# Weighed one-hots made by VectorE alone, and coefficients written expert-major, in a gated attention and product-key layer

### What does this kernel compute?

```python
s1, i1 = jax.lax.top_k(sim1, K)                      # K = 8, of 128 keys
s2, i2 = jax.lax.top_k(sim2, K)
all_scores = (s1[..., :, None] + s2[..., None, :]).reshape(b, t, H, K * K)
all_indices = (i1[..., :, None] * NK + i2[..., None, :]).reshape(b, t, H, K * K)
final_scores, pk_idx = jax.lax.top_k(all_scores, K)
final_indices = jnp.take_along_axis(all_indices, pk_idx, axis=-1)
w_down = e_down[final_indices]
w_up = e_up[final_indices]
hidden = jax.nn.silu(jnp.einsum('btd,bthkd->bthk', x, w_down))
hidden = hidden * jax.nn.relu(final_scores)
out = jnp.einsum('bthk,bthkd->btd', hidden, w_up)
x = x + jnp.tanh(g_ffn[0]) * out
```

### What was edited?

All 12 weighings are issued by VectorE, three for each half of each batch; POOL has none, and its semaphore goes. The coefficient matmuls write their 64 results 8 floats apart, so that a bank holds its 512 values as (a, j, g) and no longer as (g, j, a), where g is the group of tokens and j the token in it. `activations` reads the bank and the hidden values in that order, in which 8 neighbours in memory are 8 groups g.

```diff
-OWN_PARTS = [1, 2]
...
-            def weigh(b):
-
-                for half in range(2):
-                    pool.wait_ge(hot1_made, 2 * b + half + 1)
-                    for part in range(OWN_PARTS[b], 3):
-                        last = weighed(pool, b, half, part)
-                    last.then_inc(pool_hots_ready, 1)
...
-            weigh(0)
-            weigh(1)
...
-                    for part in range(OWN_PARTS[b]):
+                    for part in range(3):
                         last = weighed(v, b, half, part)
                     last.then_inc(hots_ready, 1)
...
-                    h = hs[b][:, :, :].rearrange("p a (j g) -> p g j a", j=4)[:, c * 8:c * 8 + 8]
-                    v.tensor_tensor(h, coef_ps[c].rearrange("p (g j a) -> p g j a", j=4, a=NI1), h, ALU.mult).then_inc(act_ready, 1)
+                    h = hs[b][:, :, :].rearrange("p a (j g) -> p a j g", j=4)[:, :, :, c * 8:c * 8 + 8]
+                    v.tensor_tensor(h, coef_ps[c].rearrange("p (a j g) -> p a j g", j=4, a=NI1), h, ALU.mult).then_inc(act_ready, 1)
...
-                        pe.wait_ge(pool_hots_ready, 2 * b + c // 2 + 1)
                     if b:
                         pe.wait_ge(act_ready, c + 1)
+                    to = coef_ps[c].rearrange("p (a j g) -> p j a g", j=4, a=NI1)
                     for gi in range(8):
                         gg = 8 * c + gi
                         for part in range(3):
-                            last = nc.tensor.matmul(coef_ps[c][:, gi * 64:(gi + 1) * 64], hot2[b][:, :, gg], w_hot1[b][:, part, :, gg],
+                            last = nc.tensor.matmul(to[:, :, :, gi], hot2[b][:, :, gg], w_hot1[b][:, part, :, gg],
                                                     start=(part == 0), stop=(part == 2))
```

More of the change, by code:

```diff
@@ L260, in program @@
         hots_ready = sem("hots_ready")
-        pool_hots_ready = sem("pool_hots_ready")
         h_filled = sem("h_filled")
```

### What did one profiled run look like?

One profiled execution on the slowest core, in us unless ns is written; L12 is line 12 of the kernel. 1 busy time (PEld: TensorE's weight loads), 2 busy tenths in 40 slices (PEclk: granted clock), 3 DMA queues, 4 the chain that ended last, 5 costly groups with the idle time before them and its releaser, 6 DMA issues.

```text
span 130.8 us, 2699 instructions; the slowest of 8 cores (127.8 to 130.8 us)
## 1 busy us (share of the span) xinstructions
PE 108.7 (83%) x1134; PEld 92.3 (71%) x1134; DVE 78.1 (60%) x212; ACT 31.2 (24%) x67; POOL 30.2 (23%) x27
## 2 busy tenths in 40 slices
PE   7369891039999698999899999999996299999991
PEld 2067770037576576688897999999995299998880
DVE  5410260007786737539999999999999965034001
ACT  3001217500267236774232533000010000000000
POOL 6300046000910320100002999300039300000000
PEclk9999999555899999999999999955599955865899
DMA  3899957699999600000000000000000000000101
GB/s 76 218 163 242 212 130 152 123 240 310 378 313 308 197 20 4 5 3 5 0 0 0 0 5 0 0 3 0 5 0 0 0 0 0 0 5 0 40 0 40
DMA packets 6696, 10.45 MB, mean 80 GB/s; under 512 B 1070, under 2 KB 5166, under 8 KB 6294
## 3 DMA queue, kind: packets, MB, share of 16 engines
q1 hardware_dynamic: 5836, 9.47, 27.5%
q0 software_dynamic: 416, 0.41, 1.5%
q10 hardware_dynamic: 432, 0.39, 1.5%
HBM read 8.61 MB, written 0.26 MB: 68 GB/s over the span
## 4 chain that ended last, share of the span: by engine, by line
PE 42%; DVE 37%; DMA 9%; issue 6%; SPq 2%; ACT 1%; POOL 0%; DVEq 0%
PE m_ps L761 10%; PE m_ps L1051 9%; DMA shared<-k_parts 5%; PE m_ps L1042 5%; DVE shared L679 5%; DVE other L287 4%; PE s_ps L761 4%; DMA ctx_sb<-ctx_t 4%; DVE top_i L610 3%; DVE hs L692 3%; DVE top_s L601 2%; DVE probs L287 2%; DVE hots L679 2%; PE far_ps L1042 2%; PE o_ps L1042 2%
## 5 line engine op out<-in xcount | busy, mean ns | idle before, releaser
L1051 PE MATMUL m_ps<-up_sb,hs 128*128 128x256 f32 x64 | 17.5, 438 | 0.0
L1024 PE MATMUL s_ps<-xn_t,down_sb 128*128 128x128 f32 x128 | 16.8, 289 | 0.0
L1024 PEld LDWEIGHTS s_ps<-xn_t,down_sb 128*128 128x128 f32 x128 | 16.1, 204 | 0.4 <-issue 0.2
L1051 PEld LDWEIGHTS m_ps<-up_sb,hs 128*128 128x128 f32 x64 | 14.2, 227 | 2.3
L287 POOL TENSOR_TENSOR other<-shared,w_parts 128x1024 bf16<-128x1024 bf16 x4 | 11.1, 2810 | 2.2 <-DVE shared L676 2.2
L401 ACT ACTIVATE probs<-s_ps 128x512 f32<-128x512 f32 x16 | 9.2, 596 | 5.8 <-PE s_ps L761 5.5
L761 PE MATMUL m_ps<-shared 91*128 91x128 bf16 (+3 forms) x40 | 3.8, 260 | 8.2 <-issue 8.2
L761 PEld LDWEIGHTS m_ps<-shared 91*128 91x128 bf16 x40 | 3.4, 130 | 10.1 <-issue 10.0
L442 ACT ACTIVATE hs<-s_ps 128x512 f32<-128x512 f32 x8 | 4.8, 598 | 23.0 <-PE s_ps L1024 23.0
L1042 PE MATMUL m_ps<-probs,hots 128*128 128x64 bf16 x48 | 6.1, 304 | 3.4 <-DVE probs L287 3.4
L287 POOL TENSOR_TENSOR probs<-hots,w_parts 128x1024 bf16<-128x1024 bf16 x2 | 5.5, 2788 | 14.2 <-DVE hots L676 14.2
(11 more groups left out here) (152 smaller groups left out, 204.3 us busy)
## 6 DMA issues: line engine op xcount, KB each, us to landing
down_sb<-down_t SPq DMA_DIRECT2D x1, 2048.0 KB, 14.0
up_sb<-up SPq DMA_DIRECT2D x1, 2048.0 KB, 19.9
wq_sb<-wq SPq DMA_DIRECT2D x2, 256.0 KB, 5.8
shared<-c_qrows SPq DMA_DIRECT2D x1, 512.0 KB
other<-c_qrows SPq DMA_DIRECT2D x1, 512.0 KB
fwq_sb<-fwq SPq DMA_DIRECT2D x1, 512.0 KB, 9.1
shared<-c_krows SPq DMA_DIRECT2D x1, 384.0 KB
other<-c_krows SPq DMA_DIRECT2D x1, 384.0 KB
```

Of the source, the lines that this page charges most:

```text
L1024: last = nc.tensor.matmul(s_ps[:, c % 2, i * T:(i + 1) * T], down_sb[:, k, a * NK:(a + 1) * NK], xn2_t[b][:, k, :], start=(k == 0), stop=( ...
L1051: last = nc.tensor.matmul(post_ps[b][:, 0:HID], hs[b][:, a, :], up_sb[:, a, :], start=(a == 0), stop=(a == NI1 - 1))
```

### How long did it take before?

| | before |
|---|---|
| time, median of 3 runs | 132.75 us (132.66 to 135.12) |
| the profiled execution: its time / span of its slowest core | 132.56 us / 130.8 us (cores 127.8 to 130.8) |
| PE (matmul) busy | 108.7 us, 83% |
| PE weight load busy | 92.3 us, 71% |
| DVE (VectorE) busy | 78.1 us, 60% |
| ACT busy | 31.2 us, 24% |
| POOL busy | 30.2 us, 23% |
| mean granted TensorE clock, slowest core | 0.869 of full speed |

### Did it help?

Faster: a run takes 4.7% less time than it did.

The changed kernel takes 126.43 us in its profiled execution (126.43 to 128.95 over 4 runs, median 127.48) against 132.75 us before. The ratio to the kernel before is 0.9532, 95% interval 0.9491 to 0.9573: 4.7% faster, some 6.2 us, where 3.4 us were forecast. (Executions in which the cores of one die ran longer at a lower clock are left out of the ratio, so it is not the quotient of the medians.)

The account below looks back on a forecast made before the run. TensorE and VectorE were taken to alternate as the limit, with TensorE setting the time from 103.79 us on. Removing its idle time gave 132.75 - 3.4 = 129.35, predicted as 129.4 us, 128.0 to 131.2 with 8 chances in 10.

Parts of the forecast that it names:

- The idle time of TensorE: Ahead of batch 1's coefficients: VectorE's first half of weighed one-hots ready at 99.2 to 99.6 us, so all 3.43 us go.
- The durations on TensorE: From 103.79 us to the end TensorE sets the time; the sum subtracted only 3.4 us, with no matmul shortened.
- The price of the stride: Coefficient matmuls: if strided results lengthen each of 192 by 40 ns, 7.7 us added, end 137.0; slower by over 2%: 0.05.
- The multiply: Batch 0's last multiply: 1.06 us to an estimated 0.7, ending at 93.3 to 93.7 us; batch 1's gives little.

### Why was the prediction wrong?

The change brings two gains, and the prediction counted one. The one it counted is the idle time of TensorE that goes when VectorE alone weighs the one-hots; the one it missed, the larger, is TensorE's clock, which the new layout of the matmul results keeps at full speed. The kernel is faster, as forecast, but the measured ratio is 0.9532 (0.9491 to 0.9573), about 126.5 us, where 129.4 us with a range of 128.0 to 131.2 was given.

- **The idle time of TensorE: right.** The prediction said that VectorE, rid of POOL beside it, would have the first half of batch 1's one-hots ready before TensorE asks, and that 3.43 us of idle time would go. The compare fell from 3.14 to 1.22 us, three weighings take 1.89 us, and no core has more than 0.1 us of idle time left there. In batch 0 the one-hots took VectorE 7.1 us for 12.4, 5.3 less, where about 4.9 was estimated. With the weighings moved alone, and the old layout, the time from the first coefficient matmul to the last matmul went from 47.75 to 44.42 us (median of the cores), 3.3 us, and the whole kernel took 0.9836 (0.9781 to 0.9892) of its time.
- **The durations on TensorE: the step that failed.** "From there to the end TensorE sets the time" was followed by a sum that left every matmul as long as it was. They were not: the hidden block behind batch 0's coefficients went from 3.50 to 1.97 us, three groups of the up-projection from 2.84 to 1.48, the last 36 matmuls from 10.02 to 8.14 (medians of the cores), together 4.8 us that the sum lacked. The main cause is TensorE's clock. Before, it fell from 1.00 to 0.5 within batch 0's coefficients, although TensorE issued them without a gap (0.54 from 84 to 92 us), and again at those of batch 1. With results written in strides, into every eighth float of the bank, it stays at 1.00. The layout change alone, POOL still weighing, kept it at 1.00 through batch 0 and all but 3.4 to 6.8 us of batch 1, shortened the tail from 47.75 to 43.30 us and took the kernel to 0.965 (0.9548 to 0.9752). The weighings alone left the fall in place in both batches. With the stride in batch 0 only, the clock stayed up in batch 0, fell in batch 1, and the last 36 matmuls took about 10.1 us. The multiply, whose order the layout changes too, is not the cause: it first runs 10.0 us into the coefficients, when the clock had long fallen in the kernel before (2.8 to 5.8 us into them). So the strided write, and not POOL's silence, keeps the clock. Why it does is not shown. Results 32 bytes apart double the time per column where nothing else limits it (4 matmuls of 512 columns in 1.89 us for 1.04). But a matmul twice as long through twice the columns, in order, about 235 ns for 128, did not keep the clock.
- **The price of the stride: the right question, seen from one side.** The strongest way to the slower side was a strided write that lengthens each coefficient matmul by 40 ns. In matmuls of 512 columns a column written 32 bytes from the last does cost twice as much, 0.42 us / 512 = 0.8 ns. At that price, an estimate for the coefficient matmuls, whose successive results lie 128 bytes apart, 64 columns are some 53 ns and fit into the 128 ns that such a matmul takes anyway. Measured, 48 of them take 6.12 us for 6.13. The cost is nothing there, and the effect on the clock is large.
- **The multiply: sized right, and probably needed.** The estimate of 0.7 us was measured as 0.69 (1.06 before). The prediction had about 0.8 us between the one-hots and TensorE's need; with the hidden block 1.2 us shorter on the slowest core, that slack is used up: the weighings end at 98.54 + 1.89 = 100.43 us and TensorE's next coefficients start at 100.48. With the old multiply, 0.37 us slower, TensorE would probably stand idle for some tenths; this was not run on its own.
- **From 7.7 us in the tail to 6.2 us in the time.** Over the cores' medians, the time from the first coefficient matmul to the last matmul fell by 47.75 - 40.04 = 7.7 us. On the slowest cores it fell by 47.54 - 40.14 = 7.40 us, but it started at 81.77 us for 80.53, 1.24 us later; 7.40 - 1.24 = 6.16, and the spans differ by 130.8 - 124.6 = 6.2. The start of the tail ranged from 77.6 to 80.5 us over the cores before and from 79.0 to 81.8 after; the work of TensorE that it follows is not touched by the change. The metric takes the slowest core, so this scatter goes into it; its cause was not looked for.

### What carries over to other kernels?

When a profile shows fp32 matmuls of one shape at two lengths, read the granted clock of every stretch first: the price of a low clock is paid in the stage behind the one that lets it fall, and a change that touches only that earlier stage can be worth more there than the idle time that one counts. Price a change of a matmul's output layout by both of its effects, the time per column and the clock, and see whether weight loads or operand reads already hide the first. Work moved from POOL to VectorE can shorten VectorE's own chain where both read SBUF at once; count what the instructions take without their neighbour.

### What was not expected of the hardware?

- TensorE's clock fell from 1.00 to 0.5 within matmuls issued without a gap (64 bf16 columns, one in 128 ns, results in order), and did not fall with the same matmuls, as dense in time, whose successive results lay 128 bytes apart (every eighth float of the bank as a set). In the kernel with the layout alone it even came back during them, from 0.58 to 0.99.
- A stride of 32 bytes doubled the spacing of 512-column matmuls at full clock, about 0.22 to 0.42 us; one of 128 bytes left that of the coefficient matmuls at 128 ns.
- A matmul of 128 bf16 columns whose moving operand lies 64 bytes apart took about 235 ns, 1.8 ns a column, where the clock was 1.00 at first (10.62 us for 48, 6 of them of 64 columns), and about 240 ns where it was 0.5 (5.42 and 5.40 us for 24 each, 3 of them of 64 columns). So in this kernel something other than TensorE's clock limits the columns of such an operand; what it is, no run shows.
